# Cross-attention and differential attention: other partitions for the stacks, batch-wise loads, and maxima rows issued by ScalarE

## The chip, the cores and the metric

The kernel runs on one core of one Trainium2 chip. Its engines are TensorE (PE; its weight loads are shown as PEld), VectorE (DVE), ScalarE (ACT), GpSimd (POOL) and SyncE (SP), which here only issues DMAs. The metric is the device time of one execution in microseconds, lower is better; "before" is the median of three runs.

## What is computed

A decoder of two layers over `x` (8 batches, 256 tokens, 256 wide). Layer 0: a gated delta rule, a cross-attention over 1601 context rows, a mixture of experts. Layer 1: a differential attention, a second cross-attention, another mixture of experts. The change touches the first cross-attention and the differential attention:

```
# both: heads of 16 dims, 16 heads
scores = clip(q @ k.T / 4, -50, 50)            # first cross-attention, 1601 keys
probs  = softmax(scores);  ctx = probs @ v     # then projection, scale, layer norm, add

attn1 = softmax(q1 @ k1.T / 4)                 # differential attention, 256 keys
attn2 = softmax(q2 @ k2.T / 4)
out   = ((attn1 - lam * attn2) @ v) @ o_w.T
```

## The kernel before

Queries and keys are float32, but the score products run in bf16. Each value is split into three bf16 parts, and products of parts are summed by stacking: a head has 16 dims, and six copies of them (parts `K_PARTS = (0, 1, 0, 2, 0, 1)` of the keys against `Q_PARTS = (0, 0, 1, 0, 2, 1)` of the queries) stand on `STACK` = 96 partitions, so that one matmul over 96 partitions adds six products. The parts are first written to memory by one DMA per tile, and come back as stacks by six DMAs, each of which fills 16 neighbouring partitions. All of these DMAs are issued by SyncE, in the order of its program, into one queue.

*Projections* (`project_parts`, line 1778). Both attentions use it. It normalises `x`, turns it, and runs 32 jobs in differential attention: four quarters of 512 tokens (two batches, a pair), four matrices (q1, k1, q2, k2), two halves. ScalarE and VectorE split each job's result into `parts` (four buffers, `NS`), SyncE stores it (line 1821). ScalarE's first step of job k waits for the store of job k - 4 (line 1896 with its wait ahead of it). After job 15 SyncE calls `load_first`, which in differential attention issues the 24 DMAs of batch pair 0 into the stack `st0` (line 2438).

*First cross-attention* (`xattn0`, from line 1976). Batches run one after another; while batch b is scored and summed, keys and values of batch b + 1 are projected in pieces. The keys come in four chunks (512, 512, 512 and 65 keys). For each, SyncE waits until VectorE has split it, stores it (line 2099), waits until that has landed, issues six DMAs into `kst` (line 2103, 256 KB each for a chunk of 512) and a load of the context for the chunk after the next (line 1998). TensorE waits for all four chunks at a batch's first scores (line 2162). Scores, exponentials on ScalarE (line 2251), clipping on VectorE (line 2311) and the product with the values (line 2183) follow in `NU` = 52 units per batch.

*Differential attention, main part* (`attn1_main`, line 2453). A stack `st` for a pair of batches holds q1, k1, q2, k2 (`[96 + 3, 4, heads, 2 batches, 256]`); two such stacks alternate by pair. A batch has 16 units of four heads' scores (line 2581), exponentials (2629), value products (2593). Ahead of these the row maxima of the scores are found: 32 pieces, each two matmuls (line 2548) and a reduction on VectorE (line 2652), placed so that the maxima of batch b + 1 are done by unit 11 of batch b. They are turned into rows (line 2553), split in three bf16 parts (`mparts`, lines 2658 to 2665), and six DMAs (line 2519) bring them to partitions 96 to 98 of `st`; the keys have ones there (a GpSimd memset, lines 2445 and 2532), so the score matmul subtracts the maximum. `load_rows(b)` waits for `mparts_done` and issues these six on SyncE, whose program is: pair 1, rows 0, rows 1, rows 2, pair 2, rows 3, rows 4, pair 3, rows 5, 6, 7. A pair's load waits until the batch that used that stack is scored.

In memory a pair's parts are `[3, 4 pairs, 256 dims x heads, 512 tokens]`, so a dim's row of a pair is 16 KB in one piece, while that of one batch is 16 pieces of 512 bytes.

## Time and profile before

| | us |
|---|---|
| median of three runs | 4694.04 |
| lowest and highest | 4693.45, 4702.98 |
| the profiled execution, its own time | 4696.95 |
| its span, first to last instruction | 4695.2 |
| TensorE busy | 3704.8 |
| VectorE busy | 2982.4 |
| ScalarE busy | 1911.2 |

Times inside the trace are counted from the start of the span. The stages of interest lie at 2262 to 3150 us (first cross-attention with its projections), 3420 to 3563 (projections of differential attention) and 3563 to 3912 (its main part). An idle time in brackets behind a row is the time the engine stood still ahead of it, and the arrow names what ended it. "PEclk" is the clock that TensorE was granted, 1.00 being 2.4 GHz and 0.50 being 1.2 GHz.

### The profile page before, as it was taken

How to read it: one execution, taken by the hardware profiler on the slowest of the kernel's cores; microseconds unless marked ns; L12 is line 12 of the kernel's file. 1: busy time of each engine (PE TensorE's matmuls, PEld its weight loads, DVE VectorE, ACT ScalarE, POOL GpSimd, SP SyncE). 2: the span in 40 equal slices, each digit the busy share in tenths (PEclk: the TensorE clock that was granted, in tenths of full speed). 3: DMA queues.
4: the chain of work that ended last, by engine and by line, in shares of the span. 5: the costliest groups of instructions: out<-in, count | busy, mean ns of one | idle time of the engine just before them, and what ended most of it. 6: DMA issues, size and time to landing. Idle time of an engine off the chain costs nothing. (4 is left out here: it accounts for less than half of the span.)

```text
span 4695.2 us, 79035 instructions
## 1 busy us (share of the span) xinstructions
PE 3704.8 (79%) x30462; PEld 2339.3 (50%) x30462; DVE 2982.4 (64%) x5420; ACT 1911.2 (41%) x3750; POOL 1303.1 (28%) x1271
## 2 busy tenths in 40 slices
PE   5999999749999999999599989974755775666454
PEld 3544444337787777887344444433422443444433
DVE  4799999955555555554467666662255665999712
ACT  3655555514444444444155555541222443222211
POOL 2344444445555555554100000002221000000022
PEclk8999999969999999999789998876876887888677
DMA  3555555544444344442655655513256441111123
GB/s 99 182 171 194 179 171 187 173 140 121 125 126 134 121 132 127 125 130 78 129 96 93 101 100 96 98 33 132 88 115 123 56 56 61 56 56 56 54 83 95
DMA packets 465898, 527.51 MB, mean 112 GB/s; under 512 B 290424, under 2 KB 380416, under 8 KB 444288
## 3 DMA queue, kind: packets, MB, share of 16 engines
q1 hardware_dynamic: 459392, 505.79, 41.0%
q0 software_dynamic: 6144, 16.79, 1.1%
q8 instruction: 241, 3.95, 0.4%
q14 instruction: 121, 0.99, 0.1%
HBM read 339.85 MB, written 187.31 MB: 112 GB/s over the span
## 5 line engine op out<-in xcount | busy, mean ns | idle before, releaser
L2251 ACT ACTIVATE xat_ex<-xat_SC 128x1024 f32<-128x1024 f32 (+1 forms) x416 | 425.6, 1023 | 440.7 <-PE xat_SC L2162 425.2
L1043 DVE SCALAR_TENSOR_TENSOR gdn_f_cv<-gdn_f_PJ,gdn_f_cw,gdn_f_cv 128x510 f32<-128x510 f32 (+2 forms) x768 | 523.9, 737 | 69.3 <-ACT gdn_f_cv L995 69.0
L931 PE MATMUL gdn_f_PJ<-gdn_f_wq,gdn_xnT 128*64 128x256 f32 x4096 | 486.0, 385 | 55.5 <-DVE gdn_f_cv L1043 34.2
L931 PEld LDWEIGHTS gdn_f_PJ<-gdn_f_wq,gdn_xnT 128*64 128x64 f32 x4096 | 277.6, 137 | 309.1 <-DVE gdn_f_cv L1043 101.5
L2311 DVE TENSOR_SCALAR xat_ex<-xat_ex,xat_high 128x1024 f32<-128x1024 f32 (+1 forms) x416 | 308.3, 750 | 192.6 <-ACT xat_ex L2251 190.2
L2162 PE MATMUL xat_SC<-xat_qst,xat_kst 96*128 96x256 bf16 (+1 forms) x1664 | 271.4, 289 | 67.4 <-DMA xat_kst<-xat_k_parts 67.1
L995 ACT ACTIVATE gdn_f_cv<-gdn_f_PJ,gdn_f_cw 128x512 f32<-128x512 f32 x256 | 175.5, 685 | 331.5 <-PE gdn_f_PJ L931 331.5
L2183 PE MATMUL xat_PV<-xat_ex,xat_vv 128*17 128x256 f32 (+1 forms) x3328 | 278.0, 408 | 24.8 <-DVE xat_ex L2311 24.7
L2162 PEld LDWEIGHTS xat_SC<-xat_qst,xat_kst 96*128 96x128 bf16 (+1 forms) x1664 | 150.1, 103 | 239.2 <-issue 131.3
L942 PE MATMUL gdn_f_ZB<-gdn_f_wz,gdn_xnT 128*128 128x512 f32 x512 | 254.0, 619 | 0.0
L1470 PE MATMUL gdn_m_bank<-gdn_m_wo,gdn_m_ogT 128*128 128x256 f32 x1024 | 251.9, 390 | 0.7 <-ACT gdn_m_ogT L1577 0.7
L2117 POOL TENSOR_TENSOR xat_rstd<-xat_mv,xat_eps_t 128x2 f32<-128x2 f32 x8 | 4.4, 550 | 860.8 <-DVE xat_mv L2361 860.8
L1142 POOL TENSOR_TENSOR gdn_f_sq<-gdn_f_kqv 128x512 f32<-128x512 f32 x128 | 146.2, 1161 | 326.4 <-ACT gdn_f_kqv L1004 326.4
L2652 DVE TENSOR_REDUCE att_mx<-att_MB 128x2 f32<-128x512 f32 x256 | 179.6, 758 | 79.5 <-PE att_MB L2548 77.0
L2629 ACT ACTIVATE att_es<-att_SC 128x1024 f32<-128x1024 f32 x128 | 130.6, 1024 | 191.1 <-PE att_SC L2581 188.8
L1470 PEld LDWEIGHTS gdn_m_bank<-gdn_m_wo,gdn_m_ogT 128*128 128x128 f32 x1024 | 187.1, 193 | 24.3 <-ACT gdn_m_ogT L1577 1.1
L1356 PE MATMUL gdn_m_bank<-gdn_m_kqv 128*128 128x256 f32 x512 | 134.2, 386 | 79.6 <-DMA gdn_m_kqv<-gdn_kqv_d 79.6
L630 DVE TENSOR_TENSOR ffn_ex_h<-ffn_ex_ps_gu,ffn_ex_act_g 128x256 f32<-128x256 f32 x78 | 33.1, 425 | 246.4 <-ACT ffn_ex_act_g L606 246.4
L1660 DVE TENSOR_TENSOR gdn_m_zk<-gdn_m_z,gdn_m_kdc 128x512 f32<-128x512 f32 x64 | 44.8, 700 | 214.5 <-ACT gdn_m_z L1556 214.5
L2963 DVE MAX8 xat_top<-xat_work 128x8 f32<-128x1601 f32 x96 | 174.6, 1819 | 0.0
L2832 PE MATMUL xat_TB<-ident,xat_att 128*128 128x128 f32 (+1 forms) x208 | 47.0, 377 | 161.2 <-DVE xat_att L2978 161.2
L1004 ACT ACTIVATE gdn_f_kqv<-gdn_f_cv 128x512 f32<-128x512 f32 x256 | 153.2, 631 | 48.4 <-DVE gdn_f_cv L1043 47.3
(366 smaller groups left out, 8397.4 us busy)
## 6 DMA issues: line engine op xcount, KB each, us to landing
gdn_kqv_d<-gdn_f_kqv SPq DMA_DIRECT2D x64, 1024.0 KB, 7.0
gdn_m_kqv<-gdn_kqv_d SPq DMA_DIRECT2D x64, 1024.0 KB, 5.2
xat_kst<-xat_k_parts SPq DMA_DIRECT2D x144, 256.0 KB, 9.2
gdn_sz_d<-gdn_f_sz SPq DMA_DIRECT2D x64, 512.0 KB, 3.6
gdn_m_gcb<-gdn_gc_rows SPq DMA_DIRECT2D x128, 256.0 KB, 4.2
gdn_m_sz<-gdn_sz_d SPq DMA_DIRECT2D x64, 512.0 KB, 3.3
xat_k_parts<-xat_parts SPq DMA_DIRECT2D x24, 768.0 KB, 3.6
gdn_f_wq<-in_gdn_wq SPq DMA_DIRECT2D x8, 1536.0 KB, 7.2
```

What stands on the lines that cost most here:

```text
L931: mm = pe.matmul(PJ[q % NPJ][64 * m:64 * m + 64, k, :], xnT[:, kt, t0:t0 + 64], wq[:, g % 2, kt, which, m * T:(m + 1) * T], start=(kt == 0 ...
L942: mm = pe.matmul(ZB[j % 2][:, :], xnT[:, kt, t0:t0 + P], wz[:, g % 2, kt, :], start=(kt == 0), stop=(kt == KT - 1))
L995: act.activation(cv[:, q % NPJ, :, :], PJ[q % NPJ][:, :, :], ACT.Copy, scale=cw[:, q // 32, q % 8, TAPS - 1:TAPS]).then_inc(tap3_done, 1)
L1004: act.activation(kqv[:, n % 2, :, e, :], cv[:, q % NPJ, :, :], ACT.Silu).then_inc(silu_done, 1)
L1043: ins_ = dve.scalar_tensor_tensor(out=cv[:, q % NPJ, :, s:T], in0=PJ[q % NPJ][:, :, 0:T - s], scalar=cw[:, g, e, j:j + 1], in1=cv[:, q % N ...
L1470: mm = pe.matmul(KS[:, cc * D:(cc + 1) * D], ogT[:, cc, u, :], wo[:, (i // B) % 2, u, :], start=(u == 0), stop=(u == VH - 1))
L2162: mm = pe.matmul(SC[g % 2][0:r, a, :], kst[:, s, k0:k0 + r], qst[:, s, hh, :], start=True, stop=True)
L2183: mm = pe.matmul(PV[quad // 2][a * 32:a * 32 + HD + 1, quad % 2 * T:(quad % 2 + 1) * T], vv[0:r, b % 2, j, hh, :], ex[0:r, g % NE_, a, :], ...
L2251: act.activation(ex[0:r, g % NE_, :, :], SC[g % 2][0:r, :, :], ACT.Exp, scale=0.25).then_inc(exped, 1)
L2311: dve.tensor_scalar(e, e, float(np.exp(-CLIP)), high[0:r, b, j:j + 1], ALU.max, ALU.min).then_inc(clipped, 1)
L2652: dve.tensor_reduce(mx[:, b % 2, t, a * NH + 2 * hp:a * NH + 2 * hp + 2], bank[:, :].rearrange("p (h t) -> p h t", h=2), AX.X, ALU.max).th ...
L2963: step(r, dve.max(top[:, t, r, :], left))
```

## The change

Four edits:

1. The six copies of a stack interleave: copy `a` of dim `d` goes to partition 6d + a instead of 16a + d, in both attentions. Both sides of a product move alike, so sums stay. Each DMA still fills 16 partitions, now every sixth.
2. In differential attention a stack is split by batch (`[99, 2, 4, heads, 256]`), so there are four slots of one batch. A batch's 24 DMAs carry 128 KB each, in pieces of 512 bytes. Batch 0's are issued one or two at a time behind the stores of jobs 16 to 31; batches 1, 2 and 3 at once at the start of the main part, batch b of 4 and later when batch b - 4 has been scored.
3. The six DMAs of the maxima's rows are issued by ScalarE: for batch 0 ahead of its first exponential, for batch b + 1 behind exponential 13 of batch b and the copy that follows it.
4. The memset of ones in each stack is issued in two halves, and the waits for them follow.

```diff
-                    if load_first is not None and k == 2 * PER - 1:
-                        for j in range(NS):
-                            sp.wait_ge(stored[j], 16 * (PER // NS))
-                        load_first(sp)
+                    if load_between is not None and k >= 2 * PER:
+                        if k == 2 * PER:
+                            for j in range(NS):
+                                sp.wait_ge(stored[j], 16 * (PER // NS))
+                        load_between(sp, k - 2 * PER)
...
-                        sp.dma_start(qst[a * HD:(a + 1) * HD, s, :, :],
+                        sp.dma_start(qst[a:STACK:len(Q_PARTS), s, :, :],
...
-                            sp.dma_start(kst[a * HD:(a + 1) * HD, s, NH * k0:NH * (k0 + w)],
+                            sp.dma_start(kst[a:STACK:len(K_PARTS), s, NH * k0:NH * (k0 + w)],
...
-        def load_pair(sp, st, p):
-            for m in range(4):
-                for k, part in enumerate(K_PARTS if m % 2 else Q_PARTS):
-                    sp.dma_start(st[k * HD:(k + 1) * HD, m, :, :, :].rearrange("d h b t -> d (h b t)"),
-                                 parts[m][part, p, :, :].rearrange("(d h) t -> d (h t)", d=HD)
-                                 ).then_inc(st_loaded[p % 2][m // 2], 16)
+        def load(sp, st, b, j):
+            m, k, part = LOADS[j]
+            sp.dma_start(st[k:STACK:len(K_PARTS), b % 2, m, :, :],
+                         parts[m][part, b // 2, :, b % 2 * T:(b % 2 + 1) * T].rearrange("(d h) t -> d h t", d=HD)
+                         ).then_inc(st_loaded[b % 4][m // 2], 16)
+
+        def load_between(sp, k):
+            for j in range(3 * k // 2, 3 * (k + 1) // 2):
+                load(sp, st0, 0, j)
...
-            pool.memset(st0[STACK:STACK + 3, 1:4:2, :, :, :], 1.0).then_inc(set_, 1)
-            pool.wait_ge(set_, 2)
+            for b in range(2):
+                pool.memset(st0[STACK:STACK + 3, b, 1:4:2, :, :], 1.0).then_inc(set_, 1)
+            pool.wait_ge(set_, 3)
...
-                load_pair(sp, st[1], 1)
-                load_rows(0)
-                for b in range(1, B):
-                    load_rows(b)
-                    if b % 2 == 0 and b + 2 < B:
-                        sp.wait_ge(scored, b * NU)
-                        load_pair(sp, st[(b // 2 + 1) % 2], b // 2 + 1)
+                load_batch(sp, st[0], 1)
+                for b in range(2, B):
+                    if b >= 4:
+                        sp.wait_ge(scored, (b - 3) * NU)
+                    load_batch(sp, st[b // 2 % 2], b)
...
-                pool.memset(st[1][STACK:FULL, 1:4:2, :, :, :], 1.0).then_inc(ones_set, 1)
+                for b in range(2):
+                    pool.memset(st[1][STACK:FULL, b, 1:4:2, :, :], 1.0).then_inc(ones_set, 1)
...
-                        if b % 2 == 0 and k % (NM // 2) == 0:
-                            pe.wait_ge(st_loaded[b // 2 % 2][a], 16 * 12 * (b // 4 + 1))
+                        if k % (NM // 2) == 0:
+                            pe.wait_ge(st_loaded[b % 4][a], 16 * 2 * len(K_PARTS) * (b // 4 + 1))
...
+                def load_rows(b):
+                    act.wait_ge(mparts_done, b + 1)
+                    for a in range(2):
+                        for k in range(3):
+                            act.dma_start(st[b // 2 % 2][STACK + k:STACK + k + 1, b % 2, 2 * a, :, :],
+                                         mparts[a * NH:(a + 1) * NH, k, :]).then_inc(row_loaded[b % 2], 16)
+
+                load_rows(0)
                 for g in range(ALL):
                     exp(g)
                     if g >= 5 and g % 4 == 1:
                         fetch(g // 4 - 1)
+                    if g % NU == TURN_MAX + 2 and g // NU + 1 < B:
+                        load_rows(g // NU + 1)
```

On SyncE, around job 16 of differential attention's projections, before (a row is line, operation, destination and source, shape, and how often it stands in a row):

```order
L1821 DMA att_k_parts<-att_pp_parts 128x3x512 x2
L2438 DMA att_st<-att_q_parts 16x8192 x6
L2438 DMA att_st<-att_k_parts 16x8192 x6
L2438 DMA att_st<-att_q_parts 16x8192 x6
L2438 DMA att_st<-att_k_parts 16x8192 x6
L1821 DMA att_q_parts<-att_pp_parts 128x3x512 x2
L1821 DMA att_k_parts<-att_pp_parts 128x3x512 x2
```

and at the same place now:

```order
L1821 DMA att_k_parts<-att_pp_parts 128x3x512 x2
L1821 DMA att_q_parts<-att_pp_parts 128x3x512
L2439 DMA att_st<-att_q_parts 16x16x256
L1821 DMA att_q_parts<-att_pp_parts 128x3x512
L2439 DMA att_st<-att_q_parts 16x16x256 x2
L1821 DMA att_k_parts<-att_pp_parts 128x3x512
L2439 DMA att_st<-att_q_parts 16x16x256
```

The 24 loads in a block have become one or two behind each store, of half the size each.

On ScalarE, in the first batch of the main part, before:

```order
L2629 ACTIVATE att_es<-att_SC 128x1024 x6
L2635 COPY att_accT<-att_PV 128x512
L2629 ACTIVATE att_es<-att_SC 128x1024 x4
L2635 COPY att_accT<-att_PV 128x512
L2629 ACTIVATE att_es<-att_SC 128x1024 x4
L2635 COPY att_accT<-att_PV 128x512
L2629 ACTIVATE att_es<-att_SC 128x1024 x4
```

and now:

```order
L2643 DMA att_st<-att_mparts 1x16x256 x6
L2631 ACTIVATE att_es<-att_SC 128x1024 x6
L2637 COPY att_accT<-att_PV 128x512
L2631 ACTIVATE att_es<-att_SC 128x1024 x4
L2637 COPY att_accT<-att_PV 128x512
L2631 ACTIVATE att_es<-att_SC 128x1024 x4
L2637 COPY att_accT<-att_PV 128x512
L2643 DMA att_st<-att_mparts 1x16x256 x6
L2631 ACTIVATE att_es<-att_SC 128x1024 x4
```

The six DMAs of batch 1's rows now stand behind 14 exponentials of batch 0, ahead of its last two.

## Rows read from the trace of the kernel before

**Rows 1.** The page's busy time: engine, us, share of the span, instructions.
```profile
PE 3704.8 (79%) x30462; PEld 2339.3 (50%) x30462; DVE 2982.4 (64%) x5420; ACT 1911.2 (41%) x3750; POOL 1303.1 (28%) x1271
```

**Rows 2.** Waits, first cross-attention: engine, line, awaited; us in total, times, longest.
```profile
PE xat_SC L2162 <- DMA xat_kst<-xat_k_parts: 67.1, 8, 16.1
```

**Rows 3.** Timeline, SyncE, end of batch 1: start, us, line, DMA.
```profile
2516.64 0.38 SPq L2099 DMA_DIRECT2D xat_k_parts<-xat_parts  x1
2520.23 2.62 SPq L2103 DMA_DIRECT2D xat_kst<-xat_k_parts  x6
2526.78 0.38 SPq L2099 DMA_DIRECT2D xat_k_parts<-xat_parts  x1
2536.26 2.62 SPq L2103 DMA_DIRECT2D xat_kst<-xat_k_parts  x6
```

**Rows 4.** Timeline, TensorE, the same boundary.
```profile
2532.80 0.63 PE L2183 MATMUL xat_PV<-xat_ex,xat_vv 65*17 65x256 f32 x8
2540.32 1.04 PE L2162 MATMUL xat_SC<-xat_qst,xat_kst 96*128 96x256 bf16 x4 [6.89 <-DMA xat_kst<-xat_k_parts]
```

**Rows 5.** Windows: us; PE, PEld, DVE, ACT, POOL busy; PEclk, DMA share, GB/s.
```profile
2521.00:2533.00 12.00, 12.00 (x116) 6.29 (x112) 8.86 (x22) 8.05 (x9) 0.00 (x0) 1.00 1.02 134
2541.00:2543.00 2.00, 2.00 (x14) 0.58 (x12) 0.55 (x1) 1.02 (x1) 0.00 (x0) 0.50 1.03 392
...
2498.00:2530.00 32.00, 32.00 (x280) 15.90 (x279) 24.27 (x47) 20.12 (x21) 0.00 (x0) 1.00 0.82 129
2540.30:2552.30 12.00, 11.47 (x60) 4.29 (x61) 3.46 (x5) 4.09 (x4) 0.00 (x0) 0.50 0.78 153
...
3640.00:3703.00 63.00, 59.79 (x574) 33.43 (x572) 54.67 (x102) 37.10 (x41) 0.00 (x0) 1.00 0.41 52
```

**Rows 6.** Timeline, projections of differential attention: SyncE's stores, ScalarE's long wait.
```profile
3473.18 2.94 SPq L1821 DMA_DIRECT2D att_q_parts<-att_pp_parts  x2
3477.47 3.81 SPq L1821 DMA_DIRECT2D att_k_parts<-att_pp_parts  x2
...
3536.90 0.58 ACT L1896 CAST att_pp_parts<-att_pp_bank 128x512 bf16<-128x512 f32 x1 [50.78 <-DMA att_q_parts<-att_pp_parts]
...
3559.25 1.29 SPq L1821 DMA_DIRECT2D att_k_parts<-att_pp_parts  x2
```

**Rows 7.** Timeline, GpSimd and VectorE, start of the main part.
```profile
3563.40 13.75 POOL L2532 MEMSET att_st<- 3x16384 bf16 x1 [116.92 <-POOLq L1808]
...
3567.25 9.93 DVE L2704 TENSOR_SCALAR att_lam<-att_lam 128x16 f32<-128x16 f32 x1 [7.09 <-DMA att_lam<-in_a_lam]
```

**Rows 8.** Timeline, TensorE, first scores of batch 0.
```profile
3618.62 1.89 PE L2581 MATMUL att_SC<-att_st 99*128 99x256 bf16 x8 [11.40 <-DMA att_st<-att_mparts]
```

**Rows 9.** Timeline, TensorE, first scores of batches 1, 3, 5, 7.
```profile
3647.86 0.60 PE L2581 MATMUL att_SC<-att_st 99*128 99x256 bf16 x4
...
3732.17 1.03 PE L2581 MATMUL att_SC<-att_st 99*128 99x256 bf16 x4 [16.15 <-DMA att_st<-att_mparts]
...
3818.75 1.03 PE L2581 MATMUL att_SC<-att_st 99*128 99x256 bf16 x4 [16.57 <-DMA att_st<-att_mparts]
...
3883.76 0.61 PE L2581 MATMUL att_SC<-att_st 99*128 99x256 bf16 x4 [3.43 <-DMA att_st<-att_mparts]
```

**Rows 10.** Timeline, rows of batches 1 and 2: VectorE's last step, SyncE's six DMAs, ScalarE.
```profile
3642.16 0.41 DVE L2665 TENSOR_TENSOR att_mparts<-att_mrest,att_mparts 32x256 bf16<-32x256 f32 x1
3642.60 3.66 SPq L2519 DMA_DIRECT2D att_st<-att_mparts  x6
...
3644.24 0.58 ACT L2635 COPY att_accT<-att_PV 128x512 f32<-128x512 f32 x1 [0.56 <-PE att_PV L2593]
...
3673.60 0.41 DVE L2665 TENSOR_TENSOR att_mparts<-att_mrest,att_mparts 32x256 bf16<-32x256 f32 x1
```

**Rows 11.** Tile `st`: the rows' DMAs, ns of one issue (min/median/max); their landing.
```profile
L2519 SPq DMA_DIRECT2D att_st<-att_mparts x48: 502/589/1087, 3601.2 to 3881.9; - x48
...
DMA to landing us min/median/max: 1.8/1.9/24.9
```

More of the change, by code:

```diff
@@ L2430, in attn1, with load_batch @@
         vv = outer.enter_context(nc.sbuf_tensor(f"{name}_vv", [P, TILES, NH, HD + 1], F32))
-        st0 = outer.enter_context(nc.sbuf_tensor(f"{name}_st0", [STACK + 3, 4, NH, 2, T], BF16))
+        st0 = outer.enter_context(nc.sbuf_tensor(f"{name}_st0", [STACK + 3, 2, 4, NH, T], BF16))
         set_ = c["sem"](f"{name}_set")
-        st_loaded = [[c["sem"](f"{name}_st_loaded{k}{a}") for a in range(2)] for k in range(2)]
-        def load_pair(sp, st, p):
-            for m in range(4):
-                for k, part in enumerate(K_PARTS if m % 2 else Q_PARTS):
-                    sp.dma_start(st[k * HD:(k + 1) * HD, m, :, :, :].rearrange("d h b t -> d (h b t)"),
-                                 parts[m][part, p, :, :].rearrange("(d h) t -> d (h t)", d=HD)
-                                 ).then_inc(st_loaded[p % 2][m // 2], 16)
+        st_loaded = [[c["sem"](f"{name}_st_loaded{k}{a}") for a in range(2)] for k in range(4)]
+        LOADS = [(m, k, part) for m in range(4) for k, part in enumerate(K_PARTS if m % 2 else Q_PARTS)]
+        def load(sp, st, b, j):
[6 more added lines that the diff above has]
+                load(sp, st0, 0, j)
+        def load_batch(sp, st, b):
+            for j in range(len(LOADS)):
+                load(sp, st, b, j)
         def set_ones(pool):
@@ L2513, in _ @@
                 sp.dma_start(lam[:, :], ins["a1_lam"].partition_broadcast(P)).then_inc(loaded, 16)
-                def load_rows(b):
-                    sp.wait_ge(mparts_done, b + 1)
-                    for a in range(2):
-                        for k in range(3):
-                            sp.dma_start(st[b // 2 % 2][STACK + k:STACK + k + 1, 2 * a, :, b % 2, :],
-                                         mparts[a * NH:(a + 1) * NH, k, :]).then_inc(row_loaded[b % 2], 16)
-                load_pair(sp, st[1], 1)
-                load_rows(0)
-                for b in range(1, B):
-                    load_rows(b)
-                    if b % 2 == 0 and b + 2 < B:
-                        sp.wait_ge(scored, b * NU)
-                        load_pair(sp, st[(b // 2 + 1) % 2], b // 2 + 1)
+                load_batch(sp, st[0], 1)
[3 more added lines that the diff above has]
+                    load_batch(sp, st[b // 2 % 2], b)
             @block.gpsimd
             def _(pool):
-                pool.memset(st[1][STACK:FULL, 1:4:2, :, :, :], 1.0).then_inc(ones_set, 1)
+                for b in range(2):
+                    pool.memset(st[1][STACK:FULL, b, 1:4:2, :, :], 1.0).then_inc(ones_set, 1)
             @block.tensor
@@ L2543, in through @@
                         t, a, hp = MAXIMA[k]
-                        if b % 2 == 0 and k % (NM // 2) == 0:
-                            pe.wait_ge(st_loaded[b // 2 % 2][a], 16 * 12 * (b // 4 + 1))
+                        if k % (NM // 2) == 0:
+                            pe.wait_ge(st_loaded[b % 4][a], 16 * 2 * len(K_PARTS) * (b // 4 + 1))
                         s = st[b // 2 % 2]
                         for i in range(2):
-                            mm = pe.matmul(bank[:, i * T:(i + 1) * T], s[0:STACK, 2 * a, 2 * hp + i, b % 2, t * P:(t + 1) * P],
-                                           s[0:STACK, 2 * a + 1, 2 * hp + i, b % 2, :], start=True, stop=True)
+                            mm = pe.matmul(bank[:, i * T:(i + 1) * T], s[0:STACK, b % 2, 2 * a, 2 * hp + i, t * P:(t + 1) * P],
+                                           s[0:STACK, b % 2, 2 * a + 1, 2 * hp + i, :], start=True, stop=True)
                     elif what == "rows":
@@ L2574, in scores @@
                         pe.wait_ge(row_loaded[b % 2], 16 * 6 * (b // 2 + 1))
[L2575 to L2576 removed]
+                        if b == 2 or b == 3:
+                            pe.wait_ge(ones_set, b - 1)
                     if g >= 2:
@@ L2580, in scores @@
                         hh = quad * 4 + k
-                        mm = pe.matmul(SC[g % 2][:, k, :], st[b // 2 % 2][:, 2 * a + 1, hh, b % 2, kt * P:(kt + 1) * P],
-                                       st[b // 2 % 2][:, 2 * a, hh, b % 2, :], start=True, stop=True)
+                        mm = pe.matmul(SC[g % 2][:, k, :], st[b // 2 % 2][:, b % 2, 2 * a + 1, hh, kt * P:(kt + 1) * P],
+                                       st[b // 2 % 2][:, b % 2, 2 * a, hh, :], start=True, stop=True)
                     mm.then_inc(scored, 1)
```

12 lines of the change are left out of this document (5 added, 7 removed).

## The prediction

> **What bounds the kernel now.** I read the page first: TensorE is busy 79% of the span [rows 1], more than any other engine, so time can come only from stretches in which TensorE stands still or runs at its lower clock. The change touches two of the stages, and there I asked the list of waits. In the first cross-attention (2.27 to 3.15 ms) TensorE waits 67.1 us in 8 pieces for the keys' stack `kst` [rows 2]: once 16.1 us at the first batch, then seven times about 7.3 us, (67.1 - 16.1)/7. SyncE's timeline at a batch boundary shows why [rows 3]: six DMAs of 256 KB (chunk 2) are issued from 2520.23; the small store of the last chunk, issued at 2526.78, has landed only at 2536.26, when the wait behind it ends, although a larger such store issued at 2516.64 into an empty queue needed 3.6 us. The last chunk's six loads then let TensorE go at 2540.32 after 6.89 us idle [rows 4]. So the queue is full of chunk 2's 1.5 MB, about 12.4 us of data: the window 2521:2533 moves 134 GB/s in all [rows 5], of which these loads are some 125. A load of 128 partitions (2541:2543) moves 392 GB/s. These loads go to 16 neighbouring partitions each, so they have a limit of their own.
>
> The same row tells the clock: after the stall TensorE is granted 0.50 (1.2 GHz) for 12 us, busy 11.47 of them; before it, 1.00 (2.4 GHz) for 32 us on end [rows 5].
>
> In differential attention there are three stalls. In its projections, 24 DMAs of 256 KB for batch pair 0 stand in the queue ahead of the stores of job 16 and later; ScalarE waits 50.78 us for its buffer [rows 6]. In its main part GpSimd's memset holds VectorE's first operation, on `lam`, for 9.93 us [rows 7]. And the rows of the maxima queue behind the pair's 6 MB: TensorE waits 11.40 us for batch 0 [rows 8], 16.15 for batch 3, 16.57 for batch 5 and 3.43 for batch 7 [rows 9].
>
> **The change part by part.** I make each term against the profiled execution (4697.0 us with a span of 4695.2), and take the sum off the median of 4694.0, which lies 3 us under it.
>
> *Every sixth partition, cross-attention.* The DMAs, their bytes and number stay; only the destination's step changes. What a strided 16-partition load moves is not in the trace. Bounds: 134 GB/s (nothing gained) and 392 GB/s (as a 128-partition load), so 12.4 us or 3.9 us for 1.5 MB. I take 6 us, nearer the fast end, because the slow row is the only one with its rows side by side, and a boundary does not need more: the load has 6.55 us (2520.23 to 2526.78) before the small store arrives.
> The Trainium skill (SBUF — State Buffer, Door 1: The DMA port swizzle) says that a partition's number decides through which of 16 ports a DMA reaches it, that four neighbours share one, and gives 27.2 GB/s for each. By it 16 neighbours have 4 ports, 109 GB/s (the trace has some 15% more); every sixth partition has 13, and six such loads together would take an estimated 4.8 us.
> With 6 us the small store lands about 2.5 us after 2526.78 (2.5 to 3.6), at 2529.3, and the six loads behind it 4.06 us later (2536.26 to 2540.32), at 2533.4. TensorE's work ends at 2532.80 + 0.63 = 2533.43. So the wait vanishes: 7 x 7.3 = 51 us. What is late next is TensorE itself.
> *The clock after it.* If no idle piece is left, TensorE should keep 1.00. The 11.47 us at half speed are 5.7 at full; ScalarE's and VectorE's steps in the same stretch keep some of it, so I take 4.5 us for each of seven boundaries, 31 us (bounds: 0 and 40).
> *First batch.* There every chunk's key load is on the path: 12.4 - 6 = 6.4 us each, three full ones, 19 us; I take 18. It shows as the longest of the eight waits, 16.1 us [rows 2], and in waits for the context behind it in the queue. Bounds 0 and 25.
> Cross-attention: 51 + 31 + 18 = 100 us.
>
> *Batch 0's loads between the jobs.* Before: the store of job 15 is issued by 3481.3, that of job 31 by 3560.5 [rows 6]. Undisturbed jobs come every 2.15 us (pairs of stores from 3473.18 and 3477.47). Sixteen more would end at 3481.3 + 16 x 2.15 = 3515.7, so 45 us go. The cover: each job now carries 1.5 loads of 128 KB beside its store. On SyncE a store costs about 0.5 us and a load in 512-byte pieces, like the rows' DMAs, 0.59 [rows 11]: with gaps 1.45 us of 2.15. On the DMA engines 384 KB + 192 KB per 2.15 us are 274 GB/s, between the two rates above: should the loads stay at 125 GB/s (1.6 us) behind a store of 1.1 us, a job would take 2.7 us and 9 us be given back. Range 36 to 46.
> *Memset in two.* `lam` landed at 3567.25 and then waited for all 13.75 us of the memset [rows 7]. Two halves end at 3570.3 and 3577.2; if VectorE gets in between, everything behind it comes 6.9 us sooner, else 0. I take 7.
> *Rows by ScalarE, batch 0.* The queue it joins is empty, so the 11.4 us go [rows 8]: issue takes 3.7 us, landing 1.9 us, while TensorE has ten maxima of batch 1 to do. Bounds 8 and 11.4, since SyncE issues 72 loads meanwhile.
> *Rows by ScalarE, later batches.* A clean batch lasts 31.44 us (3642.16 to 3673.60, [rows 10]). Batch 1 to batch 7 took 3883.76 - 3647.86 = 235.9 us [rows 9] instead of 6 x 31.44 = 188.6: 47.3 us too much, the three waits and the lower clock behind them. All of this goes, since a batch's 24 loads take 24 x 0.63 = 15 us of SyncE in a 31 us batch and start two batches ahead. But ScalarE pays: it issues the six after the copy that ends at 3644.82, so over 3644.8 to 3648.5 [rows 10, 11]; SyncE did it from 3642.60. The last of the six is issued at 3647.9 and lands at 3649.8, and TensorE's first scores of the next batch stood at 3647.86. Exps 14 and 15 are queued behind the six on ScalarE, and TensorE waits for exp 14 too, till 3649.5. So each of seven boundaries gets 2.0 us longer: 14 us given back, 33 left. TensorE has no slack to win it back (59.8 busy of 63, [rows 5]). Bounds per boundary 0.5 and 5 us (the longest such issue took 1.09 us instead of 0.59).
> The Trainium skill (DMA: Bandwidth & Descriptors, Issuing engines are not separate DMA queues) says that DMAs from ScalarE and SyncE run on the same 16 engines, so that moving the issue saves issuing time alone. By that rule rows issued beside a 6 MB backlog might still be late, which would leave the 33 us to the smaller, faster loads.
> Differential attention: 45 + 7 + 11.4 + 33 = 96 us. Sum 196 us: 4694 - 196 = 4498 us.
>
> **Rivals.**
> *A: the stride changes nothing*, since the loads are limited at their source, not by the partitions. For it: all such loads read one piece of 256 KB of memory. Against: the context's load, out of the same memory, runs at 392 GB/s [rows 5]. Then cross-attention gains nothing, and the projections 9 us less; the queue still is short enough for the rows. 196 - 100 - 9 = 87: 4607 us.
> *B: the clock falls all the same.* A boundary keeps idle pieces of 1 to 2 us (VectorE fetches and normalises), and 0.50 follows them. Then the 31 us stay: 4529 us.
> *C: the rows become the boundary of every batch.* ScalarE's issues take 1.09 instead of 0.59 us beside SyncE's loads, 3 us more, and the stall then costs the clock 2 us more (my estimate from the 47.3 us: less the three waits of 36 us, 11 us for two or three low stretches, halved for so short a stall): 7 x 5 = 35 us, 4533 us. For it: ScalarE has exps to do behind them. Against: the median of 48 issues is 0.59 [rows 11].
> *D: slower than before.* The strided destination is not cut over all 16 DMA engines. One engine moves 392/16 = 24.5 GB/s, so a 256 KB load would take 10.7 us and six 64 us. The four chunks of a batch need about 200 us instead of 102: some 700 us more, about 5400. The limit from which it decides: cross-attention would have to lose the 87 us that A gains, 11 us per batch, so six loads of a chunk would have to take about 16 us instead of 12.4. Nothing in the trace shows a strided destination, and each load has 16 rows before and after.
>
> **How the numbers follow.** Forecast 0.67, A 0.12, B 0.10, C 0.08, D 0.03. The forecast's own bounds are 4474 (no cost of ScalarE's issues, 40 us of clock) and 4535 (20 us less in the clock and first batch, 9 in the projections, 7 for the memset). A range of 4474 to 4550 covers it, B and C, and leaves out A and D, 0.15. About 0.2% (9 us) is what a measurement of this kernel tells from no change; faster by more than that is everything but D: 0.96, within it 0.01, slower 0.03.
>
> **What would show it.** Right: no wait of TensorE for `kst` over 1 us after the first batch, clock 1.00 in the 12 us behind each boundary, batch period of cross-attention near 91 us instead of 102 to 105; no wait over 5 us in the projections; differential batches of 33.4 us each with a 2 us wait for the rows. Wrong: six `kst` loads still take 12 us from issue to landing (A, D); 0.50 behind boundaries without a stall (B); batches of 36 us or more (C); VectorE's `lam` ending only with the second memset (7 us missing).

## The result, and the profile after

The changed kernel takes 4552.27 us (median of 4 runs, 4545.28 to 4556.81), the kernel before, on the same chip, 4694.86 us (4 runs, 4693.45 to 4702.98). The ratio is 0.9692, with a 95% interval of 0.9675 to 0.9708: 143 us less. The prediction of 4498 us is 54 us too low, and the time lies 2 us above the range's upper end. The profiled executions, 4696.95 and 4545.28 us (spans 4695.2 and 4543.6), differ by 152 us; the sums below are made of these two.

The page of the changed kernel, first and third line as in [rows 1]:

```profile
span 4543.6 us, 79141 instructions
...
PE 3687.0 (81%) x30462; PEld 2332.0 (51%) x30462; DVE 2974.9 (65%) x5420; ACT 1912.0 (42%) x3750; POOL 1303.5 (29%) x1273
```

TensorE does the same 30462 matmuls in 18 us less busy time. The rest of the 152 us is idle time that went.

I cut both traces at the same events, and set the lengths of the stretches beside the terms of the prediction:

| Stretch (us) | before | after | gain | predicted |
|---|---|---|---|---|
| cross-attention: first VectorE step to the first scores of batch 0 | 102.6 | 87.1 | 15.5 | 18 |
| first scores of batch 0 to last scores of batch 7 | 788.7 | 751.7 | 37.0 | 51 + 31 = 82 |
| projections: first store to the main part's memset | 114.1 | 69.4 | 44.7 | 45 |
| memset to the first scores of batch 0 | 55.2 | 37.0 | 18.2 | 7 + 11.4 = 18.4 |
| first scores of batch 0 to last scores of batch 7 | 287.1 | 254.2 | 32.9 | 33 |
| sum | | | 148.3 | 196 |

The remaining 3.4 us of the 152 lie elsewhere. Four of the five lines agree within 3 us. One falls short by 45 us: the seven batch boundaries of cross-attention.

**Those boundaries.** The waits of TensorE in the changed kernel, for comparison with [rows 2] (the same form: line, awaited, us in total, times, longest):

```profile
PE xat_SC L2163 <- DMA xat_kst<-xat_k_parts: 31.7, 8, 11.9
...
PE att_SC L2583 <- DMA att_st<-att_mparts: 7.5, 4, 3.0
```

The first batch's wait is down from 16.1 to 11.9 us. The other seven add up to 31.7 - 11.9 = 19.8 us, 2.8 each where there were 7.3. The forecast had none. SyncE's timeline at the end of batch 1 (as [rows 3]; start, us, line, DMA) tells why:

```profile
2493.66 0.36 SPq L2100 DMA_DIRECT2D xat_k_parts<-xat_parts  x1
2497.24 3.66 SPq L2104 DMA_DIRECT2D xat_kst<-xat_k_parts  x6
2503.80 0.37 SPq L2100 DMA_DIRECT2D xat_k_parts<-xat_parts  x1
2507.50 3.64 SPq L2104 DMA_DIRECT2D xat_kst<-xat_k_parts  x6
```

The small store is issued at 2503.80 and has landed at 2507.50, after 3.7 us instead of 9.5, and not the 2.5 that I took. The queue of loads ahead of it is shorter, but not gone. The last of chunk 2's six loads, issued at 2500.31, by itself (ns of its issue, then us to its landing):

```profile
L2104 SPq DMA_DIRECT2D xat_kst<-xat_k_parts x1: 597/597/597, 2500.3 to 2500.3; - x1
...
DMA to landing us min/median/max: 6.7/6.7/6.7
```

It lands at 2507.0, so the six need 9.7 us from the first issue to the last landing (14.3 us at this boundary before), where I had taken 6 and the small store comes 6.56 us behind the first issue. In the DMA engines' own records, 5 to 27 of chunk 2's 96 packets of 16 KB start only after the small store's issue at the seven boundaries, and the store lands after 3.4 to 4.9 us (3.4 where it was 7 packets, 4.9 where it was 27; mean 4.2). Before the change it was 39 to 48 packets and 9.5 to 10.8 us. The six loads behind the small store are issued in 3.64 us, where before it was 2.62 [rows 3]. TensorE's timeline at the same place (as [rows 4]):

```profile
2509.82 0.63 PE L2184 MATMUL xat_PV<-xat_ex,xat_vv 65*17 65x256 f32 x8
2512.79 0.61 PE L2163 MATMUL xat_SC<-xat_qst,xat_kst 96*128 96x256 bf16 x4 [2.34 <-DMA xat_kst<-xat_k_parts]
```

TensorE's work ends at 2509.82 + 0.63 = 2510.45, and it stands still for 2.34 us. From 2507.50 to the scores at 2512.79 it is 5.3 us (5.2 to 5.6 at the seven), and 4.06 in the prediction. With the means, 4.2 + 5.3 - 6.65 makes the 2.8 us of a boundary. And the clock (windows as in [rows 5]; the first ends at the small store, the others are the 12 us behind the boundaries of batches 1 to 2 and 2 to 3):

```profile
2472.00:2504.00 32.00, 32.00 (x280) 15.68 (x277) 25.14 (x49) 20.17 (x21) 0.00 (x0) 1.00 0.55 150
2512.80:2524.80 12.00, 11.49 (x70) 4.57 (x72) 3.99 (x8) 4.23 (x5) 0.00 (x0) 0.57 0.58 152
...
2613.70:2625.70 12.00, 11.49 (x60) 4.29 (x61) 3.46 (x5) 4.10 (x4) 0.00 (x0) 0.50 0.58 151
```

Behind all seven boundaries the granted clock is 0.50 or 0.57, mostly the lower of the two levels (1.2 and 2.4 GHz), as it was before the change behind a stall of 6.89 us. Shortening the stall from 7.3 to 2.8 us did not bring back the clock: from the first scores of batch 1 to the last of batch 7, the stalls themselves left out, the granted clock is at its lower level for 100 us, and for 112 before.

**The loads themselves** did become faster. The tile's lines, for the `kst` loads (ns of one issue min/median/max, then landing), of the kernel after:

```profile
L2104 SPq DMA_DIRECT2D xat_kst<-xat_k_parts x192: 484/589/1507, 2288.2 to 3005.7; - x192
...
DMA to landing us min/median/max: 1.8/4.5/7.2
```

and of the kernel before:

```profile
L2103 SPq DMA_DIRECT2D xat_kst<-xat_k_parts x192: 302/420/1570, 2289.8 to 3059.4; - x192
...
DMA to landing us min/median/max: 1.6/7.5/13.7
```

The landing is down from 7.5 to 4.5 us (median of all 192), and in the DMA engines' own records the median packet of 16 KB takes 1.08 us instead of 2.14. But the issue of one load is up from 0.42 to 0.59 us.

**Projections and main part.** SyncE's timeline of the projections, where [rows 6] had stores stuck behind 24 loads:

```profile
3423.98 3.82 SPq L1821 DMA_DIRECT2D att_k_parts<-att_pp_parts  x2
3429.15 0.36 SPq L1821 DMA_DIRECT2D att_q_parts<-att_pp_parts  x1
3429.69 0.59 SPq L2439 DMA_DIRECT2D att_st<-att_q_parts  x1
...
3436.03 0.37 SPq L1821 DMA_DIRECT2D att_k_parts<-att_pp_parts  x1
3436.44 1.21 SPq L2439 DMA_DIRECT2D att_st<-att_q_parts  x2
3437.75 0.60 SPq L1821 DMA_DIRECT2D att_q_parts<-att_pp_parts  x1
3438.39 0.55 SPq L2439 DMA_DIRECT2D att_st<-att_k_parts  x1
...
3460.47 0.64 SPq L1821 DMA_DIRECT2D att_k_parts<-att_pp_parts  x1
```

The stores of jobs 16 to 31 are issued from 3429.2 to 3460.5, about 2.15 us apart, with one or two loads behind each. The second memset and `lam`, as in [rows 7]:

```profile
3464.78 13.81 POOL L2534 MEMSET att_st<- 3x8192 bf16 x2 [71.81 <-POOLq L1808]
```

```profile
3468.07 3.66 DVE L2716 TENSOR_SCALAR att_lam<-att_lam 128x16 f32<-128x16 f32 x1 [7.94 <-DMA att_lam<-in_a_lam]
```

`lam` lasts 3.66 us instead of 9.93. It ends at 3471.73, which is 3464.78 + 6.95, the half of the 13.81: VectorE came in between the two memsets. The first scores of batch 0 begin at 3501.77 without a wait. At the later boundaries TensorE waits for the rows four times, at most 3.0 us (in a second execution of this kernel seven times, 13.9 us in all, at most 3.0), as here at batch 1 (the long waits of [rows 9] are gone):

```profile
3532.55 0.61 PE L2583 MATMUL att_SC<-att_st 99*128 99x256 bf16 x4 [1.95 <-DMA att_st<-att_mparts]
```

ScalarE at the same boundary:

```profile
3526.84 3.76 ACTq L2643 DMA_DIRECT2D att_st<-att_mparts  x6
3530.70 1.94 ACT L2631 ACTIVATE att_es<-att_SC 128x1024 f32<-128x1024 f32 x2 [3.28 <-PE att_PV L2595]
```

Its six issues take 3.76 us, and the two exponentials behind them start when the issues are done. The batches take 30.8, 34.5, 34.0, 34.7, 32.9, 32.9 and 31.2 us (forecast 33.4).

### The profile page after: what moved, and what is told of

It is laid out like the page before. It is cut to its first block and busy times, and to the rows that moved or that the text cites. A ratio compares the mean times of both kernels' runs of the same rounds, so it can differ in the third digit from the quotient of the medians.

```text
span 4543.6 us, 79141 instructions
## 1 busy us (share of the span) xinstructions
PE 3687.0 (81%) x30462; PEld 2332.0 (51%) x30462; DVE 2974.9 (65%) x5420; ACT 1912.0 (42%) x3750; POOL 1303.5 (29%) x1273
## 5 line engine op out<-in xcount | busy, mean ns | idle before, releaser
L2163 PE MATMUL xat_SC<-xat_qst,xat_kst 96*128 96x256 bf16 (+1 forms) x1664 | 268.8, 287 | 32.0 <-DMA xat_kst<-xat_k_parts 31.7
L2664 DVE TENSOR_REDUCE att_mx<-att_MB 128x2 f32<-128x512 f32 x256 | 173.1, 708 | 34.5 <-PE att_MB L2550 32.1
```

What stands on the lines that cost most here:

```text
L2163: mm = pe.matmul(SC[g % 2][0:r, a, :], kst[:, s, k0:k0 + r], qst[:, s, hh, :], start=True, stop=True)
L2664: dve.tensor_reduce(mx[:, b % 2, t, a * NH + 2 * hp:a * NH + 2 * hp + 2], bank[:, :].rearrange("p (h t) -> p h t", h=2), AX.X, ALU.max).th ...
```

## The experiments

All of them are full kernels, each measured beside the kernel before on the same chip. My theory at the start was: the stride takes the long stall away, and what is left at the cross-attention boundary is the chain "small store 3.7 us, six loads 5.3 us"; the clock falls because of what is left of the stall.

### Every part alone

First the kernel before with the stride in cross-attention alone:

```diff
-                        sp.dma_start(qst[a * HD:(a + 1) * HD, s, :, :],
+                        sp.dma_start(qst[a:STACK:len(Q_PARTS), s, :, :],
-                            sp.dma_start(kst[a * HD:(a + 1) * HD, s, NH * k0:NH * (k0 + w)],
+                            sp.dma_start(kst[a:STACK:len(K_PARTS), s, NH * k0:NH * (k0 + w)],
```

> The kernel before, with the interleaved partitions in the first cross-attention alone; differential attention is as before. From the two traces cross-attention gave 52 us (first scores 15 us sooner, 37 us over the seven boundaries) and differential attention 96 us. If the two parts add, this run saves 52 us: 4643 us. Rival: the parts are not separate, and some of the 52 us comes from what runs between them; then it is off by more than 8 us.

Measured: 4652.65 us (4644.67 to 4655.59) beside 4707.05, ratio 0.9879 (0.9862 to 0.9895): 54 us less.

The opposite is the changed kernel with cross-attention's two lines back in blocks, which leaves the change of differential attention.

> The changed kernel with the stacks of the first cross-attention back in blocks of 16 neighbouring partitions; all of differential attention is the changed one. If the parts add: 4695 - 96 = 4599 us, 47 to 52 us above the changed kernel. With it the stalls for the keys are back at 7 us and the issue of a key load is back at 0.42 us instead of 0.59 us, if the strided destination is what made the issue longer; if the issue is slower for another reason it stays 0.59.

Measured: 4606.14 us (4602.07 to 4617.58), ratio 0.9783 (0.9766 to 0.9799): 101 us less. The wait and the issue of this kernel:

```profile
PE xat_SC L2163 <- DMA xat_kst<-xat_k_parts: 69.6, 8, 16.3
```

```profile
L2104 SPq DMA_DIRECT2D xat_kst<-xat_k_parts x192: 302/420/1497, 2299.2 to 3073.9; - x192
```

The two parts make 54 + 101 = 155 us, where the ratio of the changed kernel makes 145 of 4707; each ratio is uncertain by some 8 us, so they add up as far as these runs can tell. The whole miss lies in cross-attention: forecast 100, measured 54, while differential attention, forecast at 96, gives 101. And the issue of a load is back at 0.42 us with the blocks, so its 0.59 belongs to the strided destination.

### Earlier loads of the last chunk's keys

If only the lateness of the chain is at fault, starting it earlier should close the stall. The changed kernel's order of pieces, with the last chunk's keys one piece earlier:

```diff
-        PIECES += keys_of(LAST - 1) + values_of(LAST - 1)[:2] + keys_of(LAST) + values_of(LAST - 1)[2:] + values_of(LAST)
+        PIECES += keys_of(LAST - 1) + values_of(LAST - 1)[:1] + keys_of(LAST) + values_of(LAST - 1)[1:] + values_of(LAST)
```

> The changed kernel, and in the first cross-attention the keys of the last chunk are projected two units (about 3.2 us) earlier, ahead of one more value piece. Theory: what is left of each boundary's stall, 2.8 us, is the chain small store 3.7 us and last loads 5.3 us, and the clock falls because of this stall alone. Then the stall goes to 0 to 1 us, the clock stays at 1.00 behind the boundary, and seven boundaries give 7 x (2.8 + 4.5) = 51 us: 4501 us. Rival: the clock falls behind a boundary whatever the load does, since VectorE's fetch and normalise leave TensorE idle pieces there; then only the stall goes, 20 us: 4532 us. Rival two: the small store now queues behind chunk 2's data and the stall stays: 4552 us.

Measured: 4547.24 us (4540.14 to 4554.28), ratio 0.9661 (0.9645 to 0.9677), within the noise of the changed kernel. The waits, and the issues of the small store (KB each, then median us from issue to landing):

```profile
PE xat_SC L2163 <- DMA xat_kst<-xat_k_parts: 28.6, 8, 10.3
```

```profile
xat_k_parts<-xat_parts SPq DMA_DIRECT2D x8, 97.5 KB, 6.8
```

In the changed kernel that landing was 4.3 us:

```profile
xat_k_parts<-xat_parts SPq DMA_DIRECT2D x8, 97.5 KB, 4.3
```

SyncE at the end of batch 1, in this kernel:

```profile
2499.85 3.65 SPq L2104 DMA_DIRECT2D xat_kst<-xat_k_parts  x6
2503.77 0.37 SPq L2100 DMA_DIRECT2D xat_k_parts<-xat_parts  x1
2510.50 3.64 SPq L2104 DMA_DIRECT2D xat_kst<-xat_k_parts  x6
```

The small store is issued 3.9 us behind chunk 2's first load instead of 6.6, and lands 10.7 us behind it, where it was 10.3. So its landing does not follow its issue; it follows chunk 2's 1.5 MB, as the expectation's second rival had it. The stall stays at (28.6 - 10.3)/7 = 2.6 us. So the order of the two chunks matters as a pair, and the next attempt moves both.

### Both chunks' keys earlier, and the changed kernel again

The changed kernel ran again as the comparison on this chip:

> The changed kernel once more, on the same chip as the next three, as their base. 0.969 of the kernel before, as measured first.

Measured: 4548.91 us (4542.66 to 4554.56), ratio 0.9681 (0.9658 to 0.9703). The seven stalls are 2.5 to 3.8 us, and the eight batches take 760.1 us in this execution, 8 more than in the one above.

Then the keys of chunk 2 and of the last chunk both one piece earlier, ahead of the value piece that stood before them:

```diff
-        PIECES += keys_of(LAST - 1) + values_of(LAST - 1)[:2] + keys_of(LAST) + values_of(LAST - 1)[2:] + values_of(LAST)
+        held = PIECES.pop()
+        PIECES += keys_of(LAST - 1) + [held] + values_of(LAST - 1)[:1] + keys_of(LAST) + values_of(LAST - 1)[1:] + values_of(LAST)
```

> The changed kernel with the keys of both the last two chunks projected two units earlier, each ahead of one more value piece, so that the last two sets of key loads both start about 3.2 us sooner. Theory: the clock falls behind a boundary because of the 2.8 us stall. Then the stall is under 0.5 us at all seven boundaries, the clock stays at 1.00, and the changed kernel loses 7 x (2.8 + 4.5) = 51 us. Rival: the clock falls there whatever the load does, because of other idle pieces; then 7 x 2.8 = 20 us go and the granted clock in the 12 us behind a boundary stays near 0.5. Rival two: the chain is no shorter since VectorE's splits or the context's loads hold it: 0 us.

Measured: 4511.01 us (4505.81 to 4517.01), ratio 0.9607 (0.9583 to 0.9631): 38 us less than the changed kernel on the same chip. The waits of this kernel:

```profile
PE xat_SC L2164 <- DMA xat_kst<-xat_k_parts: 11.0, 2, 10.1
```

One wait at the first batch, and a single one of 0.9 us at one boundary. The windows of 12 us behind four of its boundaries:

```profile
2415.50:2427.50 12.00, 11.07 (x82) 4.79 (x76) 5.63 (x13) 5.65 (x6) 0.00 (x0) 0.72 0.65 155
2508.80:2520.80 12.00, 9.37 (x94) 4.41 (x91) 7.71 (x17) 6.73 (x7) 0.00 (x0) 1.00 0.61 154
2601.80:2613.80 12.00, 10.92 (x76) 4.29 (x76) 5.72 (x14) 5.64 (x6) 0.00 (x0) 0.72 0.60 153
...
2788.30:2800.30 12.00, 9.38 (x94) 4.43 (x91) 7.71 (x17) 6.71 (x7) 0.00 (x0) 1.00 0.71 154
```

and behind one of the changed kernel's, in its second execution:

```profile
2715.00:2727.00 12.00, 11.45 (x60) 4.27 (x61) 3.46 (x5) 4.09 (x4) 0.00 (x0) 0.50 0.57 152
```

At 1.00 TensorE does 94 matmuls in 9.4 busy us, at 0.50 it does 60 in 11.5. Four of the seven windows have 1.00 (2508.80, 2696.20, 2788.30, 2880.40), three have 0.72 (2415.50, 2601.80, 2972.50); of these only 2601.80 has a stall of TensorE for the keys before it. The batches take 714.5 us (periods 93.2, 93.0, 94.4, 92.1, 92.1, 92.1 behind the first), 37 to 46 less than the changed kernel's 751.7 and 760.1. The 91 us per batch of the prediction is nearly reached. Seven stalls of 2.8 us make 20 us; the other half, 17 to 26 us, I put down to the clock, since the time at its lower level outside the stalls goes from 100 us (109 in the second execution) to 41. The expected 51 us were too many by 13; the three windows at 0.72 may be a part of that.

### The new order without the stride

Is the order alone enough? The kernel before with the same two lines:

> The kernel before, with the keys of the last two chunks projected two units earlier and nothing else changed: is the stride needed at all in cross-attention, or would the order of the pieces have done it? The data of chunk 2 still take 12.4 us, so the chain from its loads to the batch's first scores is as long as before, 20 us, and starts 3.2 us earlier: the stall goes from 7.3 to 4 us, the clock stays at 0.50 behind it, and 7 x 3.2 = 22 us are gained: 4673 us where before is 4695. Rival: the clock comes back here too, and 55 us are gained.

Measured: 4684.7 us (4677.76 to 4691.8) beside 4700.55, ratio 0.9958 (0.9944 to 0.9972): 16 to 20 us less.

```profile
PE xat_SC L2163 <- DMA xat_kst<-xat_k_parts: 50.7, 8, 15.4
```

A stall of (50.7 - 15.4)/7 = 5.0 us stays, and the batches take 775.0 us instead of 788.7. The expectation had 4 us of stall and 22 us of gain. On the block loads the order gives 20 us at most, on the strided loads 38. Chunk 2's loads are issued 2.3 us earlier against the end of TensorE's work here (mean of seven boundaries, 15.4 instead of 13.1 us ahead of it), and the stall shrinks by the same 2.3 us. The granted clock behind it stays at 0.50 to 0.55.

### Every second partition

If what helps is that the 16 rows stand apart, a smaller step should do a part of it. The two lines of cross-attention, with pairs of copies woven into blocks of 32:

```diff
-                            sp.dma_start(kst[a:STACK:len(K_PARTS), s, NH * k0:NH * (k0 + w)],
+                            sp.dma_start(kst[a // 2 * 32 + a % 2:a // 2 * 32 + 32:2, s, NH * k0:NH * (k0 + w)],
```

and likewise for `qst`.

> The changed kernel with another layout in the first cross-attention: copy a on every second partition of a block of 32 (two copies interleave), so a DMA still fills 16 partitions but these span 32 instead of 91. If what counts is that no more than about two DMA engines write to the same group of partitions, six key loads take 6 to 7 us as with every sixth partition, and the time is that of the changed kernel within 5 us. If the span over many partitions counts, they take about 9 us, between 12.4 and 6, the stall at a boundary is 5 us and the time 15 to 20 us longer. If the stride alone makes an issue slower, it stays 0.59 us.

Measured: 4556.67 us (4555.7 to 4561.82), ratio 0.9705 (0.9683 to 0.9728), 8 us more than the changed kernel (the intervals of the two ratios overlap).

```profile
PE xat_SC L2163 <- DMA xat_kst<-xat_k_parts: 37.7, 8, 12.7
```

```profile
L2104 SPq DMA_DIRECT2D xat_kst<-xat_k_parts x192: 485/589/1660, 2288.8 to 3014.2; - x192
...
DMA to landing us min/median/max: 1.9/4.9/7.7
```

The stall is (37.7 - 12.7)/7 = 3.6 us, between the changed kernel's 2.8 and the 7.3 of the blocks. The median packet takes 1.24 us, near the 1.08 of step 6 and far from the 2.14 of the block. The issue is 0.59 us here too, so both steps cost it alike. Nearly all that the change gives in cross-attention is had at step 2.

The Trainium skill (SBUF — State Buffer, Door 1: The DMA port swizzle) has 4 ports of 27.2 GB/s under 16 neighbours and 8 under every second of 32; by its formula every sixth of 96 has 13, or 14 for the last two copies. A DMA of 256 KB spread over the 16 engines would by it have packets of an estimated 2.41 us for the block and 1.20 for step 2, beside the 2.14 and 1.24 of the records. Step 6 would by it be an estimated 0.80 (the 4.8 us of the prediction, by six), and the records have 1.08; what limits it there wasn't tried.

### The rows on SyncE instead of ScalarE

Is the stall at the boundaries of differential attention ScalarE's issues or the rows' lateness? In the changed kernel the rows go back to SyncE, now ahead of the batch loads that come after them:

```diff
-                for b in range(2, B):
-                    if b >= 4:
-                        sp.wait_ge(scored, (b - 3) * NU)
+                load_rows(0)
+                load_batch(sp, st[1], 2)
+                load_rows(1)
+                load_batch(sp, st[1], 3)
+                for b in range(4, B):
+                    sp.wait_ge(scored, (b - 3) * NU)
...
+                    load_rows(b - 2)
...
-                    if g % NU == TURN_MAX + 2 and g // NU + 1 < B:
-                        load_rows(g // NU + 1)
```

> The changed kernel, with the maxima's rows issued by SyncE again, each set placed between the batch loads so that it never waits behind one. Theory: ScalarE's issues cost about 2 us in each of seven boundaries of differential attention; with them gone a batch lasts 31.4 us again: 14 to 20 us less, 4535 us. Rival: the rows on ScalarE were needed, and on SyncE they wait behind the loads: 0 or more, 4552 us or slower.

Measured: 4552.22 us (4546.85 to 4558.31), ratio 0.9675 (0.9659 to 0.9691), the changed kernel's within the noise, and not the 14 to 20 us less that the theory forecast. The eight batches take 250.9 us instead of 254.2, but other executions with ScalarE's issues take 250.3 to 254.5. Three of the last four batch periods are 31.4 to 31.8 us and one is 33.0, where the changed kernel has 34.7, 32.9, 32.9 and 31.2. So ScalarE's six issues cost up to some 1.5 us at a boundary (forecast 2.0). One boundary loses it again, since SyncE issues the rows of batch 2 behind the loads of batch 4 (that batch period is 36.6 us):

```profile
3569.19 0.61 PE L2596 MATMUL att_SC<-att_st 99*128 99x256 bf16 x4 [3.45 <-DMA att_st<-att_mparts]
```

### Blocks in differential attention

The changed kernel with this one line back leaves the slots, the split memset and ScalarE's rows as they are:

```diff
-            sp.dma_start(st[k:STACK:len(K_PARTS), b % 2, m, :, :],
+            sp.dma_start(st[k * HD:(k + 1) * HD, b % 2, m, :, :],
```

> The changed kernel with the batch loads of differential attention back on 16 neighbouring partitions each; batch-wise slots, the loads between the jobs and the rows on ScalarE stay, and so do the interleaved stacks of cross-attention. If the split into batches is what gave the 96 us there, since a load of 128 KB takes about 1.0 us at 125 GB/s against 0.65 us of SyncE for its issue, the projections lose up to 9 us (2.7 us of data per job instead of 2.15 us) and the main part nothing: 0 to 12 us more than the changed kernel. If the stride is what gave it, 30 us or more are lost.

Measured: 4581.15 us (4567.85 to 4587.55) beside 4700.55, ratio 0.9749 (0.9732 to 0.9765). That is 27 us more than the changed kernel by the two ratios, 22 by the spans of the profiled executions; I had expected at most 12. The projections lose 1 us (70.3 instead of 69.4). Of the 22 us, 17 are lost in the main part (9.7 ahead of the first scores, 7.4 in the batches) and 4 in the batches of cross-attention, where the two kernels are alike:

```profile
3515.48 1.89 PE L2583 MATMUL att_SC<-att_st 99*128 99x256 bf16 x8 [9.69 <-DMA att_st<-att_mparts]
...
3550.77 1.03 PE L2583 MATMUL att_SC<-att_st 99*128 99x256 bf16 x4 [5.36 <-DMA att_st<-att_mparts]
```

The rows' DMAs alone, from issue to landing, here:

```profile
L2643 ACTq DMA_DIRECT2D att_st<-att_mparts x48: 510/611/1172, 3499.8 to 3753.2; - x48
...
DMA to landing us min/median/max: 1.8/1.9/12.4
```

and in the changed kernel:

```profile
L2643 ACTq DMA_DIRECT2D att_st<-att_mparts x48: 510/611/961, 3495.8 to 3730.8; - x48
...
DMA to landing us min/median/max: 1.8/1.9/2.8
```

The median is the same. The late ones are those of batch 0, 10.1 to 12.4 us, and of batch 1, 6.7 to 7.6 us, issued while SyncE's block loads are under way. Batch 0's first packet starts 6.8 us after its issue, and 1.5 us in the changed kernel. So ScalarE's issue joins an empty queue, but its packets still start late while the backlog of SyncE's slow loads is moved; it is a wait of 9.7 us, nearly the 11.4 of [rows 8]. ScalarE alone, as I had priced it for batch 0, does not bring the rows in time. Nor is it needed: with the rows on SyncE ahead of batch 2's loads (the run above) TensorE doesn't wait for them at batch 0 either. The trace agrees here with the rule that DMAs of all issuers interleave on the same 16 engines (the Trainium skill, DMA: Bandwidth & Descriptors, Issuing engines are not separate DMA queues).

### A version that beats both

The earlier keys, the rows on SyncE, and the memsets cut in eight pieces:

```diff
-                pool.memset(st0[STACK:STACK + 3, b, 1:4:2, :, :], 1.0).then_inc(set_, 1)
-            pool.wait_ge(set_, 3)
+                for q in range(4):
+                    pool.memset(st0[STACK:STACK + 3, b, 1:4:2, 4 * q:4 * q + 4, :], 1.0).then_inc(set_, 1)
+            pool.wait_ge(set_, 9)
...
+                for q in range(4):
+                    pool.memset(st[1][STACK:FULL, b, 1:4:2, 4 * q:4 * q + 4, :], 1.0).then_inc(ones_set, 1)
```

> A candidate for the fastest: the changed kernel with the key chain two units earlier, the maxima's rows issued by SyncE between the batch loads, and the memsets of ones cut in eight. The parts should add. The key chain gives 51 us if the clock theory holds and 20 us if it doesn't; the rows 7 x 1.5 = 10 us; the memsets: VectorE's normalising waits about 11 us for the one in the projections, which shrinks to 2 to 4 us, and lam's wait of 3.6 us to under 1.7: 10 us. Together 71 us, or 40 us where the clock stays low, under the changed kernel of the same chip.

Measured: 4490.92 us (4487.15 to 4498.62), ratio 0.9567 (0.9544 to 0.959), 58 us less than the changed kernel and the fastest of all. The stretch from the projections' first step to their first store takes 19.8 us instead of 28.5. There the memset held VectorE as well; in the changed kernel:

```profile
3378.38 15.06 DVE L1932 TENSOR_SCALAR att_pp_xn<-x_sb,att_pp_mv,att_pp_rstd 128x256 f32<-128x256 f32 x4 [0.28 <-POOL att_pp_rstd L1838]
```

and in this version:

```profile
3337.90 6.39 DVE L1932 TENSOR_SCALAR att_pp_xn<-x_sb,att_pp_mv,att_pp_rstd 128x256 f32<-128x256 f32 x4 [0.28 <-POOL att_pp_rstd L1838]
```

Four steps of VectorE take 6.39 instead of 15.06 us. The 71 us that I expected were 13 too many; the earlier keys alone were overestimated by the same 13.

## Why the prediction was right or wrong, step by step

- **Stall in cross-attention, 51 us: the mechanism right, the size wrong.** Chunk 2's loads were what held the small store, and they got faster. But 2.8 us of each 7.3 stayed, so 31 us came instead of 51. The step that failed is "a boundary does not need more: the load has 6.55 us". The 6 us were the data alone, and the six loads need 9.7 us from the first issue to the last landing. So the small store still queues behind them: "lands about 2.5 us after" its issue became 3.7 at the end of batch 1 and 4.2 on average, and the 2.5 rested on no row. A second term was mis-sized. "The six loads behind it 4.06 us later": 5.3 measured, since the issue of six strided loads takes 3.64 instead of 2.62 us; my statement that the DMAs stay the same but for the step left out that their issue changes. The forecast had a margin of 0.1 us (TensorE's work ends 6.65 us after the store's issue in both kernels, and 2.5 + 4.06 = 6.56), and I did not ask what comes if it is missed.
- **The clock behind it, 31 us: wrong by nearly all.** The sum hung it on the first step. A stall of 2.0 us and more leaves 0.50 to 0.57, so of the 31 us only 5.8 came back (37.0 in all, less the 31.2 of the stalls), and nothing in the second execution, whose batches take 760.1 us. That most of the price comes once the stall is gone, the run with both chunks' keys earlier showed: 788.7 - 714.5 = 74 us of the forecast's 82, of which the stalls are 50 and the rest, put down to the clock, 24 of the 31, with 1.00 behind four boundaries and 92.1 us per batch. Rival B had this outcome, 0.50 all the same, but for another reason (idle pieces of VectorE's steps, without a stall). That reason accounts for little: with the stall gone, the 12 us behind a boundary still hold 2.6 us of idle pieces (9.4 busy), and in four of seven the clock stays at 1.00 all the same; two have 0.72.
- **First batch, 18 us: right** (15.5). 6 us for a chunk's data was nearly right too: each engine has one packet of each of the six loads, 6 x 1.08 = 6.5 us.
- **Projections, 45 us: right** (44.7), but for the reason that the loads are spread out over the jobs; the stride adds 1 us here (the run with blocks in differential attention), where the prediction had given it up to 9.
- **Memset in two, 7 us: right.** VectorE gets in between the halves. **Rows of batch 0, 11.4 us:** the two together gave 18.2 of 18.4. The cause was misread: I gave the 11.4 us to the empty queue of ScalarE, and with slow block loads 9.7 of them come back on that same queue. My sentence on the rule that would leave the gain to the smaller, faster loads was the truer one, for this batch too, not only for the later ones.
- **Rows of later batches, 33 us: right** (32.9), in part by luck, since two small errors cancel: ScalarE's issues cost up to some 1.5 us instead of 2.0 at a boundary, and four waits for the rows (7.5 us) were left where I had counted on none beyond it.
- **Rivals.** A (the stride changes nothing) is out: packets of 1.08 instead of 2.14 us. C is out: batches of 30.8 to 34.7 us, not 36 or more, and issues of 0.61 us. D is out: the strided loads land sooner, not later. The range failed by 2 us because I gave the bounds of each cross-attention term separately, and never the case in which 3.6 us of the landing and a slower issue both hold, and the clock falls with them. The landing of 3.6 us was in [rows 3], and gives a stall of 3.6 + 4.06 - 6.65 = 1.0 us; with an issue of 0.59 us, which I used for differential attention's loads [rows 11] and not for these, it is 2.0, near the 2.34 that came.

What stays open: how long the small store would take in an empty queue (the least seen is 3.4 us, with 7 packets of chunk 2 still to start), and why two boundaries show 0.72 without a stall; two others show 0.86 in the fastest version. Neither was tried.

## What to carry to other kernels

Where a load fills only some 16 partitions, place its rows apart (here every second or every sixth partition), and count the dearer issue. Ask when the last load has landed, and not only how long its data take: here the small store next in the queue still waited for chunk 2's. Where a stall is predicted to vanish with a margin of a tenth of a microsecond, work out the sum again with the margin missed, with all that hangs on the stall (here the clock, more than the stall itself) as one case. And look at what orders two transfers as a pair: moving only the second one ahead brought nothing, moving both brought 38 us.

## What the runs showed of the hardware

- **Granted clock after short stalls.** Stalls of 2.0 to 3.8 us (fourteen, in the changed kernel and its second run) leave 0.50 to 0.57 in the 12 us behind them, as 6.9 us did before; a stall of 0.9 us left 0.72; none left 1.00 in four windows of six and 0.72 in two. Rival C of the prediction had halved the loss for so short a stall.
- **The issue of a DMA to strided partitions** takes 0.59 us on SyncE, 0.42 to a block of neighbours (median of the 192 key loads); steps of 2 and 6 cost the same.
- **Packets of 16 KB to 16 partitions:** 2.14 us side by side, 1.24 at step 2, 1.08 at step 6. Of the 54 us that the change gives in cross-attention, step 2 has all but 8.
- **A small store behind large loads** lands with them and not with its own issue: 3.4 to 4.9 us with 5 to 27 of their packets still to start, 9.5 to 10.8 with 39 to 48 of the block loads' packets.
- **A queue of its own does not shield a small DMA:** rows of 8 KB issued by ScalarE took up to 12.4 us beside SyncE's block loads and at most 2.8 beside the strided loads; the median of 48 is 1.9 in both.
- **GpSimd's memset** on 3 partitions (13.8 us in two halves) holds VectorE's steps until the running piece ends; in eight pieces, 8.7 us of the projections come back.
